# A fused state-space convolution and adapter layer: the order of generation at the start of the first scan

**Profile.** How to read it: one execution, slowest core, us unless ns; L and a number is a source line. 1 busy time by engine, 2 the same in 40 slices (tenths; PEclk the granted TensorE clock), 3 DMA queues, 4 the chain that set the end, 5 groups by cost and what they waited for, 6 DMA issues and landing times.

```text
span 334.2 us, 5332 instructions
## 1 busy us (share of the span) xinstructions
PE 313.7 (94%) x1806; PEld 263.1 (79%) x1806; DVE 232.0 (69%) x344; ACT 188.0 (56%) x320; POOL 4.6 (1%) x18
## 2 busy tenths in 40 slices
PE   0597999998999998999999999999999999999996
PEld 0496999997999897788788788788788788788784
DVE  6998697997999999999593493493492583573400
ACT  5989859989887984706505406406407308308202
POOL 0400000000000000000000000000000000000000
PEclk9999999999999999999999999999999999999999
DMA  7900799007902262033241241331332422423003
GB/s 251 425 8 5 254 344 398 16 0 229 384 19 65 63 181 74 1 136 116 78 173 63 90 161 63 119 132 63 145 106 75 156 83 99 157 58 122 3 0 126
DMA packets 23382, 42.10 MB, mean 126 GB/s; under 512 B 2616, under 2 KB 14280, under 8 KB 21962
## 3 DMA queue, kind: packets, MB, share of 16 engines
q1 hardware_dynamic: 23222, 41.69, 35.4%
q10 hardware_dynamic: 148, 0.26, 0.2%
HBM read 33.48 MB, written 8.46 MB: 126 GB/s over the span
## 4 chain that ended last, share of the span: by engine, by line
PE 69%; DVE 16%; ACT 10%; issue 4%; DMA 1%; DVEq 0%; ACTq 0%
PE psU L633 18%; PE psU L628 18%; PE psU L645 18%; PE psV L558 3%; PE psY L515 3%; PE psY L612 2%; PE psU L649 2%; ACT turn L667 2%; DVE sa L1011 2%; PE psU L472 2%; DVE st L1017 2%; PE psV L458 2%; ACT sx L704 2%; DVE sx L1021 2%; ACT sx L705 1%
## 5 line engine op out<-in xcount | busy, mean ns | idle before, releaser
L645 PE MATMUL psU<-w_lo,xs_hi 128*128 128x512 f32 x256 | 64.9, 395 | 0.0
L633 PE MATMUL psU<-w_hi,xs_lo 128*128 128x512 f32 x256 | 64.5, 398 | 0.0
L628 PE MATMUL psU<-w_hi,xs_hi 128*128 128x512 f32 x256 | 62.4, 395 | 2.1 <-ACT xs_hi L911 2.1
L892 ACT ACTIVATE res<-psU 128x512 f32<-128x512 f32 x32 | 18.4, 596 | 76.3 <-PE psU L649 76.1
L628 PEld LDWEIGHTS psU<-w_hi,xs_hi 128*128 128x128 f32 x256 | 48.0, 188 | 14.1 <-issue 2.5
L633 PEld LDWEIGHTS psU<-w_hi,xs_lo 128*128 128x128 f32 x256 | 47.5, 188 | 12.5 <-issue 1.6
L645 PEld LDWEIGHTS psU<-w_lo,xs_hi 128*128 128x128 f32 x256 | 48.2, 188 | 11.6
L1255 DVE TENSOR_TENSOR xs_lo<-xt,xs_hi 128x1024 fp32r<-128x1024 f32 x16 | 19.6, 1224 | 32.1 <-ACT xs_hi L867 31.6
L1245 DVE TENSOR_TENSOR zt<-x,mask 128x1024 f32 (+1 forms) x15 | 30.0, 2003 | 1.4 <-DVE xt L1248 1.2
L545 PE MATMUL psY<-x,toep 128*128 128x256 f32 x96 | 29.1, 385 | 1.3 <-ACT x L734 1.3
L873 ACT ACTIVATE h_stk<-h_sum 32x256 fp32r<-32x256 f32 x8 | 3.3, 418 | 42.2 <-DVE h_sum L1279 42.2
(11 more groups left out here) (148 smaller groups left out, 430.0 us busy)
## 6 DMA issues: line engine op xcount, KB each, us to landing
x<-xT SPq DMA_DIRECT2D x8, 1024.0 KB, 8.9
xt<-xB SPq DMA_DIRECT2D x16, 512.0 KB, 4.2
out<-res SPq DMA_DIRECT2D x32, 256.0 KB, 2.0
window<-kdir SPq DMA_DIRECT2D x8, 512.0 KB, 7.0
toep<-kpad SPq DMA_DIRECT2D x7, 512.0 KB, 3.9
w_raw<-wT SPq DMA_DIRECT2D x1, 2048.0 KB, 7.2
w_raw<-wT SPq DMA_DIRECT2D x2, 1024.0 KB, 10.0
a_raw<-loraA SPq DMA_DIRECT2D x32, 64.0 KB, 1.9
```

The lines of the kernel that those rows point to most:

```text
L628: pe.matmul(acc(u, cols), xs_hi[u][:, c, :], w_hi[:, c, cols], start=(c == 0), stop=False)
L633: pe.matmul(acc(u, cols), xs_lo[u][:, c, :], w_hi[:, c, cols], start=False, stop=False)
L645: pe.matmul(acc(u, cols), xs_hi[u][:, c, :], w_lo[:, c, cols], start=False, stop=False)
L892: act.activation(res[u][:, 512 * half:512 * half + 512], psU[:, 4 * u + 2 * half:4 * u + 2 * half + 2, :].rearrange("p a f -> p (a f)"), A ...
```

**Timings so far.**

| | before |
|---|---|
| median of 3 runs | 336.68 us |
| the profiled execution | 335.98 us, span 334.2 us |
| TensorE products, busy | 313.7 us (94%) |
| VectorE, busy | 232.0 us (69%) |
| ScalarE, busy | 188.0 us (56%) |
| granted TensorE clock, mean | 1.00 |
| TensorE busy from 27.10 to 37.26 us | 8.37 of 10.16 us |
| TensorE busy from 66.83 to 134.26 us | 63.87 of 67.43 us |
| TensorE busy from 134.26 us to the end | 196.70 of 199.94 us |

**Task.**

```python
def reference(x, lens, slots, log_dt, C, log_A_real, A_imag, D, W, b, lora_As, lora_Bs):
    # x: (32, 64, 1024), 64 heads, 64 complex states each
    dt = exp(log_dt);  A = -exp(log_A_real) + 1j * A_imag;  dtA = A * dt[:, None]
    Ct = (C[..., 0] + 1j * C[..., 1]) * (exp(dtA) - 1) / A
    K = 2 * einsum('hn,hnl->hl', Ct, exp(dtA[:, :, None] * arange(1024))).real
    y = causal_convolution(x, K) + x * D[:, None]      # along the last axis
    x = x + y * (arange(1024)[None, :] < lens[:, None])[:, None, :]
    # adapter layer, rank 16, 32 slots
    h = einsum('bti,bir->btr', x, lora_As[slots])
    return x + (einsum('bti,oi->bto', x, W) + b) + 2 * einsum('btr,bro->bto', h, lora_Bs[slots])
```

**Patch.** Group 2 is generated second and group 0 third, and every step of the preparation is put in that order on ScalarE and VectorE. TensorE makes V of group 2 straight after the first injection, and V and the injection of group 3 ahead of the first direct product; the three products without use between the first two groups go. ScalarE's order through the first scan is rewritten to match, and one of its copies of the bias moves to a later place. VectorE's exponential series runs over `log_dt` alone, 64 columns wide, and the exponential of `log_A_real` becomes an activation on ScalarE. In the loop, the adapter's products of the first tile of a pair come after all its low products. At the end of the convolution, `low_w(2)` and `low_w(3)` move behind the last pieces of the first tile, and ScalarE's first split comes behind two copies.

```diff
@@ -275,7 +276,7 @@
         def swaps(k, d):
             return 2 * sum(e >= SWAP_FROM[j] for j in range(k + 1) for e in SCAN if (j, e) <= (k, d))
 
-        GEN = (1, 0, 2, 3, 4, 5, 6, 7)
+        GEN = (1, 2, 0, 3, 4, 5, 6, 7)
         gen_at = {q: k for k, q in enumerate(GEN)}
 
...
@@ -558,22 +559,20 @@
                 pe.matmul(psV[:, 0, 0:256], cst[:, C_EYE:C_EYE + P], cst[:, 0:256], start=True, stop=True)
             make_v(1, 0)
             inject(1)
-            make_k_direct(0, 1)
-            for _ in range(WARM_GAP):
-                pe.matmul(psY[:, 1, 0:256], cst[:, C_EYE:C_EYE + P], cst[:, 0:256], start=True, stop=True)
-            make_v(2, 1)
+            make_v(2, 0)
+            make_k_direct(0, 2)
+            make_k(1, 2)
             inject(2)
-            make_k(1, 2)
-            make_k(2, 2)
+            make_v(3, 2)
+            inject(3)
+            make_k(2, 3)
+            make_k(3, 3)
             direct(0, 0)
-            make_v(3, 3)
             direct(0, 1)
-            inject(3)
-            make_k(3, 3)
+            make_v(4, 4)
             direct(0, 2)
-            make_v(4, 4)
+            inject(4)
             direct(0, 3)
-            inject(4)
             make_k(4, 4)
             outputs(1, range(0, 3))
             make_v(5, 5)
...
@@ -637,17 +636,24 @@
                         lora_h(0)
                         lora_h(1)
 
+            def by_lora(t, u, i, half):
+                if half == 0:
+                    pe.wait_ge(h_step, i * HS + HS)
+                    pe.wait_ge(b_ready, t + 1)
+                pe.matmul(acc(u, halves[half]), h_stk[:, u, :], b_stk[u][:, halves[half]],
+                          start=False, stop=True).then_inc(out_ready, 1)
+
             def by_w_lo(t, u, i):
                 for half, cols in enumerate(halves):
                     for c in split_at:
                         if half == 0 and u == 0:
                             pe.wait_ge(w_lo_ready, split_at[c] + 1)
                         pe.matmul(acc(u, cols), xs_hi[u][:, c, :], w_lo[:, c, cols], start=False, stop=False)
-                    if half == 0:
-                        pe.wait_ge(h_step, i * HS + HS)
-                        pe.wait_ge(b_ready, t + 1)
-                    pe.matmul(acc(u, cols), h_stk[:, u, :], b_stk[u][:, cols],
-                              start=False, stop=True).then_inc(out_ready, 1)
+                    if u == 1:
+                        by_lora(t, u, i, half)
+                if u == 0:
+                    by_lora(t, u, i, 0)
+                    by_lora(t, u, i, 1)
 
             pe.wait_ge(w_hi_ready, NG)
             with pe.Fori(0, NT // 2) as i:
...
             act.dma_start(bias_in, bias2).then_inc(in_bias, 16)
 
+            act.wait_ge(in_par, 16)
+            act.activation(tmp[:, H:2 * H], prm[:, 1, :], ACT.Exp).then_inc(ea_ready, 1)
             act.wait_ge(in_bias, 16)
             act.activation(b_stk[0][ones_rows, :], bias_in, ACT.Copy).then_inc(bias_step, 1)
             act.wait_ge(in_small, 64)
             act.wait_ge(bias_step, 1)
             act.activation(bias_hi, b_stk[0][ones_rows, :].bitcast(F32), ACT.Identity,
                            scale=cst[ones_rows, C_SEL:C_SEL + 1]).then_inc(bias_step, 1)
-            act.activation(bias_in, bias_in, ACT.Identity,
-                           scale=cst[ones_rows, C_SEL + 1:C_SEL + 2]).then_inc(bias_step, 1)
-
             act.wait_ge(rates_ready, 2)
             act.activation(tmp[:, 4 * H:5 * H], tmp[:, 2 * H:3 * H], ACT.Tanh, scale=0.5).then_inc(act_param, 1)
             act.activation(tmp[:, 5 * H:6 * H], tmp[:, 2 * H:3 * H], ACT.Exp, scale=float(Q)).then_inc(act_param, 1)
@@ -759,43 +764,44 @@
             act.wait_ge(lam_args, 2)
             act.activation(tmp[:, 8 * H:12 * H], tmp[:, 8 * H:12 * H], ACT.Sin, scale=TWO_PI).then_inc(act_param, 1)
             sines(1)
-            turns(0)
+            turns(2)
+            turns(0, range(0, 5))
             act.wait_ge(lag_args, 2)
             act.activation(lag_arg[:], lag_arg[:], ACT.Sin, scale=TWO_PI).then_inc(lag_act, 1)
-            turns(2, range(0, 4))
+            sines(2)
+            turns(0, range(5, G))
+            copy_v(1)
+            turns(3, range(0, 2))
             sines(0)
-            copy_v(1)
-            turns(2, range(4, G))
-            turns(3, range(0, 2))
-            sines(2)
-            turns(3, range(2, 6))
+            turns(3, range(2, G))
+            copy_v(2)
+            copy_u(1)
             k_rows(0)
-            copy_u(1)
-            turns(3, range(6, G))
-            copy_v(2)
+            k_rows(1)
             sines(3)
             copy_u(2)
-            k_rows(1)
+            copy_v(3)
+            turns(4)
             k_rows(2)
-            turns(4)
+            copy_u(3)
+            k_rows(3)
+            sines(4)
             take_y(0, 0)
-            copy_v(3)
-            sines(4)
             turns(5, range(0, 4))
+            act.activation(bias_in, bias_in, ACT.Identity,
+                           scale=cst[ones_rows, C_SEL + 1:C_SEL + 2]).then_inc(bias_step, 1)
+            swap(0, 4)
             take_y(0, 1)
-            copy_u(3)
             turns(5, range(4, G))
-            swap(0, 4)
-            k_rows(3)
-            turns(6, range(0, 4))
             swap(0, 5)
+            turns(6, range(0, 2))
+            copy_v(4)
+            swap(0, 6)
+            sines(5)
             take_y(0, 2)
-            copy_v(4)
-            sines(5)
-            swap(0, 6)
-            turns(6, range(4, G))
+            turns(6, range(2, G))
+            copy_u(4)
             take_y(0, 3)
-            copy_u(4)
             swap(1, 1)
             k_rows(4)
...
@@ -902,9 +908,9 @@
 
 
             gather_a(0, 0, 0)
-            split_first(slice(0, EARLY), 1)
             for r in range(YQ - 2):
                 take_y(NG - 1, r)
+            split_first(slice(0, EARLY), 1)
             split_first(slice(EARLY, LATE), 2)
             act.wait_ge(first_hi, 2)
             act.wait_ge(x1_first, 3)
...
@@ -1037,8 +1043,8 @@
 
             dve.memset(coef_lag[:, HD:HD + 3, :], 0.0).then_inc(edge_made, 1)
 
-            logs = prm[:, 0:2, :].rearrange("p k h -> p (k h)")
-            k2, r2, q2_, p2 = col(12, 2), col(14, 2), col(16, 2), col(18, 2)
+            logs = prm[:, 0, :]
+            k2, r2, q2_, p2 = col(12), col(14), col(16), col(18)
             dve.wait_ge(in_par, 16)
             step(dve.tensor_scalar(k2, logs, LOG2E, ROUND, ALU.mult, ALU.add))
...
@@ -1049,8 +1055,9 @@
             step(dve.tensor_tensor(q2_, q2_, r2, ALU.mult))
             for c in (1.0 / 120, 1.0 / 24, 1.0 / 6, 0.5, 1.0):
                 step(dve.scalar_tensor_tensor(q2_, q2_, c, r2, ALU.add, ALU.mult))
-            step(dve.scalar_tensor_tensor(col(0, 2), q2_, 1.0, p2, ALU.add, ALU.mult))
+            step(dve.scalar_tensor_tensor(dt, q2_, 1.0, p2, ALU.add, ALU.mult))
             dve.tensor_tensor(theta, aim, dt, ALU.mult).then_inc(rates_ready, 1)
+            dve.wait_ge(ea_ready, 1)
             dve.scalar_tensor_tensor(decay, ea, -1.0, dt, ALU.mult, ALU.mult).then_inc(rates_ready, 1)
             dve.wait_ge(rates_ready, 2)
...
@@ -1137,27 +1140,32 @@
             dve.tensor_tensor(coef[N:P, :, 1], m2[N:P, :], m1[N:P, :], ALU.subtract).then_inc(coef_ready, 1)
             rotation(1)
             powers(1)
+            dve.wait_ge(dve_step, lag_round)
+            dve.tensor_tensor(lag_arg[:], lag_arg[:], lag_whole[:], ALU.subtract).then_inc(lag_args, 1)
+            wrap(2)
+            magnitude(2)
+            rotation(2)
+            powers(2)
             wrap(0)
             dve.wait_ge(lag_act, 2)
             scaled = mark(dve.tensor_tensor(lag_arg[:], lag_arg[:],
                                             lag_mag[:].unsqueeze(1).to_broadcast([P, 2, HD, ND]), ALU.mult))
             dve.tensor_scalar(d_dir[:], d_sb[:, 0:ND_DIR, :], cst[:, C_FIRST:C_FIRST + 1], None,
                               ALU.mult).then_inc(d_dir_ready, 1)
+            magnitude(0)
             dve.wait_ge(dve_step, scaled)
             for a in range(2):
                 parts = mark(dve.tensor_tensor(lag_whole[:, a], lag_arg[:, a],
                                                coef[:, 0:HD, a].unsqueeze(2).to_broadcast([P, HD, ND]), ALU.mult))
-            magnitude(0)
+            powers(0)
             dve.wait_ge(dve_step, parts)
             dve.tensor_tensor(coef_lag[:, 0:HD, :], lag_whole[:, 0], lag_whole[:, 1], ALU.subtract).then_inc(lag_ready, 1)
-            powers(0)
-            wrap(2)
-            magnitude(2)
-            rotation(2)
-            powers(2)
+            wrap(3)
             magnitude(3)
             rotation(3)
-            wrap(3)
+            dve.wait_ge(act_param, 2)
+            dve.tensor_tensor(lam_own[:], s_own, eq, ALU.mult).then_inc(lam_ready, 1)
+            dve.tensor_tensor(lam_cross[:], s_cross, eq, ALU.mult).then_inc(lam_ready, 1)
```

(37 more changed lines are left out.)

**Forecast.** The prediction took TensorE, busy 94% of the span in one fixed order, to bound the kernel. Gains of 6.2 us less 2.8 us of new waits gave 3.4 us net and 333.5 us, between 331.8 and 335.6.

**Effect.** The kernel now needs 1.4% less time.

The changed kernel takes 332.01 us (median, 331.89 to 332.20) against 336.82 us for the kernel before on the same chip (335.93 to 336.98): ratio 0.9863, 95% interval 0.9845 to 0.9882, so 4.8 us less. The profiled execution took 331.9 us with a span of 330.0 us, where the one of before took 335.98 us with 334.2 us. Its mean granted clock is 1.00, as before.

A forecast was written before the change was run, and what follows sets the result against it.

The forecast's parts named there:

- 6.2 us of gains: Coming off TensorE's path: products without use, waits ahead of the second V and its injection, exponential series, end of the convolution.
- 2.8 us of new waits: On TensorE in the first scan: 2.2 us ahead of the third V and 0.6 us ahead of the third injection.
- the end, 1.9 us foreseen: End of the convolution: low weight pieces (2.35 us of VectorE) cause TensorE's 2.10 us wait; 1.9 us taken as gained.
- a lower clock: Strongest way to the other side: new wait ahead of the third V and later scans lower the granted clock; 338.5 us.
- slack of a microsecond or so, nothing either way: Loop's reordered adapter products and seven low pieces made after the first tile: a microsecond or so of slack, no effect.
- the wait of 2.2 us ahead of V of group 3: First scan: ScalarE and VectorE need 5.4 us, an injection of 3.27 us covers them, some 2.2 us of waiting left.
- 0.6 ahead of that group's injection: First scan: the third injection has no filler ahead of it, so TensorE waits another 0.6 us.
- The windows of group 0: At the direct kernel row: it comes a little later, but the windows have as long to arrive as before.
- The middle: Where VectorE's scans are nearly as dense as TensorE: some of the net 3.4 us may be lost.
- 1.56 us of products without use and 1.18 us of waiting behind them: TensorE ahead of the second V: both go, as group 2 generated second finds its powers ready.
- The third term: TensorE's wait ahead of the second injection: 0.62 us, to come off its path.
- 0.9 us for the series: VectorE's exponential series on half the columns: 0.07 us less for each of some 13 steps; warm-up begins that much earlier.

**Why the prediction was right in direction and range, and 1.5 us short.**

The prediction was 333.5 us, 331.8 to 335.6, from a sum of 6.2 us of gains less 2.8 us of new waits. The kernel takes 332.0 us: faster, in the range, with 4.8 us gained where 3.2 were forecast. Of the 1.6 us between them about 1.0 lies in the new waits, which came out as 1.83 us. The rest is smaller than what one execution of the kernel before differs from the next at full clock (335.53 to 336.61 us on one chip).

**The main cause.** The largest single part lies at the end of the convolution. Before, VectorE made two low weight pieces (2.35 us) between the pieces of the first tile. At the same point ScalarE made a split (0.95 us) ahead of two copies (1.06 us) that VectorE needs for its next piece. TensorE idled 2.10 us ahead of its first adapter product. With the weight pieces moved behind and the split behind the copies, the wait is gone; between the start of the last group and that product the changed kernel takes 7.65 us instead of 9.60, so 1.95 us less. Putting back the weight pieces alone brought the 2.10 us back (334.1 us in an execution at full clock, 335.42 us in the median, against 332.0), and putting back ScalarE's old order alone brought 1.91 us back (334.02 us). The rest of the 4.2 us between the two spans is the new order of the first scan (alone, on the kernel before, 1.4 us of span and 335.43 against 336.93 us) and the narrow series (0.7 us of VectorE's time; with it wide the kernel took 332.89 us, 0.9 more). 1.95, 1.4 and 0.7 to 0.9 come to 4.05 to 4.25.

**Right size, half of the cause unnamed: the end, 1.9 us foreseen.** The prediction read the wait ahead of the first adapter product as paid nearly in full, and it was. It gave VectorE's weight pieces as the cause. They alone would not have done it: with the pieces moved and ScalarE in its old order, 1.91 us of the wait stayed.

**Missed: what the idle time did to the clock.** The prediction saw a lower clock only as a danger of the new kernel. It was a cost of the old one. One execution with the lower clock was traced, of the kernel before without its three products without use. There the granted clock fell to 0.50 behind 2.11 us of idle time ahead of the first adapter product, and sixteen products took 5.53 us instead of 4.00. The other kernels with this wait have a second level too, with a mean clock of 0.995:

| kernel with the wait | executions at 0.995 | span there and at full clock, us |
|---|---|---|
| before, one chip | 6 of 19 | 335.4 and 334.4 (medians) |
| before, another chip | 8 of 15 | 335.4 and 334.7 (medians) |
| before with the new order of the first scan | 2 of 6 | 334.5 and 332.8 to 333.7 |
| changed, weight pieces put back | 6 of 10 | 333.5 to 333.7 and 332.1 to 332.2 |
| changed, ScalarE's old order put back | 4 of 10 | 333.3 to 333.5 and 331.7 to 332.1 |

No execution of the three kernels without this wait, four each, was under 0.999. That the clock fell at the same place in these executions is inferred from this, not traced. The Trainium skill says in "TensorE: Matmul & The Clock Gate", in the section "The HAM clock gate", that the throttled state is the default and that activity releases it; the falling and returning clock of this trace agrees. How much of the 4.8 us is clock stays open: before's median stands 0.84 us above its traced execution (336.82 against 335.98 us), but the clocks of those executions are not on record, and at full clock the kernel before reached 336.87 us on another chip.

**Wrong: "slack of a microsecond or so, nothing either way" in the loop.** The prediction said this of moving the adapter's own product behind all low products of the first tile and of making more low weight pieces ahead of it. With that product put back between the two halves of the low products, TensorE waited 1.61 us for its operand (the adapter's stack, `h_stk`) and the kernel took 333.98 us, 2.0 more. TensorE had come forward by 4.12 us and the stack only by 1.86, as VectorE has two more weight pieces ahead of it (151.93 to 150.07 us). So the prediction took for neutral an edit without which most of what the end won is lost, and even with it the stack is ready only 0.15 us before TensorE asks for it.

**Mis-sized: the wait of 2.2 us ahead of V of group 3, and 0.6 ahead of that group's injection.** They were 0.62 us and none. (By the prediction's own numbers, 5.4 less 3.27, the first is 2.1.) The chain of two copies of states, two kernel rows, sine and powers took 5.06 us against 5.4 foreseen, but it started 1.26 us before the injection of group 2, not with it: that injection had itself been held up. In their stead came 0.43 us ahead of the first injection (of group 1) and 0.78 us ahead of the kernel row of group 0, both on ScalarE's copies of V. New waits were 1.83 us in place of 2.8. The windows of group 0, said to have as long to arrive as before, held TensorE for 0.16 us. The middle, from the first output product to the last group, where the prediction feared a loss, gained 0.37 us.

**Right sum, with one term that hangs on the other: 1.56 us of products without use and 1.18 us of waiting behind them.** Both went, as said. But the 1.56 us are no gain of their own. Taken out of the kernel before alone, the products left a wait of 2.37 us, and the time was 337.3 against 336.9 us. The gain is that V of group 2 no longer waits for its powers. The third term, 0.62 us ahead of the injection of group 2, went too.

**A little too large, and by another path: 0.9 us for the series.** Five steps took 1.60 us at 128 columns and 1.26 at 64: 0.07 us a step, as estimated. The other eight steps gave less, and all 13 together gave 0.72 us. The first product starts 0.89 us earlier, as the parameters also arrived 0.16 us earlier in that trace (3.86 against 4.02 us); over eight traces they arrive anywhere from 3.86 to 4.18 us. The Trainium skill's "VectorE: DVE Perf Modes" states, in its section "The TRN2 errata", that operations with sources in SBUF pay a fixed extra latency per instruction; half the columns for four fifths of the time agrees. The prediction let the gain pass through an earlier warm-up. With the series wide the warm-up ended even earlier than in the changed kernel (21.3 against 21.7 us) and TensorE waited 1.55 us for ScalarE's copy of V, so the gain came through ScalarE. There the new order has four more table activations ahead of that copy, three of them (1.25 us) right in front of it, and so the first injection starts at 23.91 us before and after: the series only pays back what the order costs at that point.

**What to carry to other kernels.**

When the bottleneck engine waits at the seam of two stages, list every engine's work between the two events on both sides of the wait: here VectorE's and ScalarE's stood side by side, and only both edits together brought the 1.95 us. When a seam moves earlier, look for the next operand whose maker did not move as far, and give the bottleneck engine other work ahead of it. Products without use that fill a wait cost nothing as long as the wait is there (taken out alone, they left the time at 337.3 against 336.9 us, with a lower clock); take them out only with the cause of the wait.

**What the runs showed of the hardware.**

- In one traced execution an idle time of 2.11 us on TensorE was followed by a granted clock of 0.50; in four others, with 1.91 to 2.12 us of idle time at the same place, the clock stayed at 1.00. With that wait put back, six of ten executions of one kernel had a mean clock of 0.995 and 1.4 us more span, and four had neither. One trace at full clock can therefore hide a cost that the median has: that kernel's traced execution took 334.11 us, its median was 335.42 us.
- The same 36 matmul records of the warm-up took 10.71 us in one kernel and 9.40 us in another. In the profile the granted clock reads 1.00 over both, but the first records take twice as long as the later ones (up to 0.76 against 0.38 us in the first of the two kernels), and the longer warm-up has more of the slow ones. Neither length set the start of the first injection in the new order; why they differ was not tried.
